# The 16 leftover product rows of CIN layer 1 as one stacked, rounded matmul

### Which function is being tuned?

```python
B, F, D = 512, 32, 32
e = stack([tbl_f[ids[:, f]] for f in range(32)], axis=1)          # (B, F, D), f32
# two layers of 128 channels; both see x0 = e
def cin(x0):
    prev, outs = x0, []
    for W in (filter_0, filter_1):                                # (1, F * M, 128)
        z = einsum('bhd,bmd->bhmd', x0, prev).reshape(B, F * M, D)  # M = 32, then 128
        cur = relu(einsum('bpd,pn->bnd', z, W[0]))
        prev = cur; outs.append(cur)
    return sum(concatenate(outs, axis=1), axis=-1)                # (B, 256)
h = concatenate([cin(e), dense_ctx], axis=1)                      # (B, 272)
y = relu(relu(h @ W_top1 + b_top1) @ W_top2 + b_top2) @ W_top3    # (B, 1)
```

### What does the change do?

The weights and the product rows of the fifth matmul are kept three times, in 96 partitions: w_few holds the rounded weights, the rounded weights again and the rest that rounding leaves; few holds the rounded product, the rest of the product and the rounded product again. One F32R matmul of 96 rows adds them up. ScalarE rounds (few_hi), VectorE takes the rest (few_lo). The product of this matmul moves to step 14, its rounding to 17, its rest to 20 and its matmul to 26; the four F32 products move from 14, 16, 18, 20 to 16, 18, 20, 22 and their matmuls from 16, 18, 20, 22 to 18, 20, 22, 24. The transfer for it is issued first instead of last. z1's semaphore counts four products, and a semaphore of its own counts the fifth. In the diff the declarations of the semaphores are left out.

```diff
@@ -55,6 +55,7 @@
 PER_STEP = HG * ED
 UNITS = G * PER_STEP
 J = 5
+FEW = 3 * F
 EARLY = 26
 GATHER_TILES = 8
 K1T = 3
...
@@ -64,8 +65,10 @@
 STAGE = 5
 X_T = 8
 X_REP = 9
-PRODUCT = [14, 16, 18, 20, 22]
-LAYER1 = [16, 18, 20, 22, 24]
+PRODUCT = [16, 18, 20, 22, 14]
+FEW_HI = 17
+FEW_LO = 20
+LAYER1 = [18, 20, 22, 24, 26]
 CUR1_HI = 27
 CUR1_LO = 28
 SUM1 = 30
...
@@ -136,6 +139,8 @@
         x_rep = sb("x_rep", [P, COLS])
         rolled = sb("rolled", [P, J, COLS])
         z1 = sb("z1", [P, J, COLS])
+        few = sb("few", [FEW, COLS], F32R)
+        w_few = sb("w_few", [FEW, N1], F32R)
         cur1_hi = sb("cur1_hi", [P, 2, COLS], F32R)
         cur1_lo = sb("cur1_lo", [P, 2, COLS], F32R)
         sum1 = sb("sum1", [P, BLOCKS, COLS])
...
@@ -275,18 +285,17 @@
             def shift(tile):
 
                 sp.wait_ge(s_x_rep, tile + 1)
+                if due(tile):
+                    sp.wait_ge(s_z_few, tile)
+                sp.dma_start(rolled[0:FEW, J - 1], x_rep[F // 2:F // 2 + FEW]).then_inc(
+                    s_rolled[J - 1], 16)
                 for j in range(J - 1):
                     if due(tile):
-                        sp.wait_ge(s_z1, J * (tile - 1) + j + 1)
+                        sp.wait_ge(s_z1, (J - 1) * (tile - 1) + j + 1)
                     for q in range(Q):
                         k = Q * j + q
                         sp.dma_start(rolled[F * q:F * (q + 1), j], x_rep[k:k + F]).then_inc(
                             s_rolled[j], 16)
-
-                if due(tile):
-                    sp.wait_ge(s_z1, J * tile)
-                sp.dma_start(rolled[0:3 * F, J - 1], x_rep[F // 2:F // 2 + 3 * F]).then_inc(
-                    s_rolled[J - 1], 16)
 
             shift(0)
             with sp.Fori(1, NT) as tile:
...
@@ -396,6 +405,8 @@
             for g in range(0, G, 2):
                 nc.scalar.activation(w2_hi[:, g:g + 2], w2[:, g:g + 2], ACT.Copy).then_inc(
                     s_w2_hi, 1)
+            act.wait_ge(s_w1, 1)
+            nc.scalar.activation(w_few[:], w1[0:FEW, J - 1], ACT.Copy).then_inc(s_w_few_hi, 1)
             act.wait_ge(s_dense_in, DENSE_IN)
             nc.scalar.activation(dense_f[:], dense[:], ACT.Copy).then_inc(s_dense_hi, 1)
             nc.scalar.activation(w_dense_f[:], w_dense[:], ACT.Copy).then_inc(s_dense_hi, 1)
...
@@ -420,9 +431,17 @@
 
                 act.wait_ge(s_x_t, tile + 1)
                 if due(tile):
-                    act.wait_ge(s_z1, J * tile)
+                    act.wait_ge(s_z_few, tile)
+                    act.wait_ge(s_z1, (J - 1) * tile)
                 nc.scalar.activation(x_rep[:], bank_of(par, X_T, "x_t")[:],
                                      ACT.Copy).then_inc(s_x_rep, 1)
+
+            def few_hi(tile):
+
+                act.wait_ge(s_z_few, tile + 1)
+                if due(tile):
+                    act.wait_ge(s_l1, J * tile)
+                nc.scalar.activation(few[:], z1[0:FEW, J - 1], ACT.Copy).then_inc(s_few_hi, 1)
 
             def relu_hi(tile, par):
                 act.wait_ge(s_l1, J * (tile + 1))
...
@@ -461,6 +480,8 @@
                             copy_scale(tile, its_pair, par)
                         for tile, _, par in layer1_work(pair, p, s, X_REP):
                             copy_x(tile, par)
+                        for tile, _, _ in layer1_work(pair, p, s, FEW_HI):
+                            few_hi(tile)
                         for tile, _, par in layer1_work(pair, p, s, CUR1_HI):
                             relu_hi(tile, par)
                         if live(2 * pair + p) and s % WAYS == 1:
...
@@ -489,7 +510,6 @@
         def _(dve):
             for part in (dense, w_dense, sum1, sum2_v, sum2_p):
                 nc.vector.memset(part[:], 0.0).then_inc(s_zeroed, 1)
-            nc.vector.memset(rolled[3 * F:, J - 1], 0.0).then_inc(s_zeroed, 1)
             dve.wait_ge(s_w1_in, 32)
             nc.vector.tensor_tensor(w1[:], w1[:], w1_back[:], ALU.add).then_inc(s_w1, 1)
             for n, g in enumerate(range(0, G, 2)):
...
@@ -505,15 +525,33 @@
             nc.vector.tensor_tensor(w_dense_f[2 * F:], w_dense[2 * F:],
                                     w_dense_f[2 * F:].bitcast(F32), ALU.subtract).then_inc(
                                         s_dense_f, 1)
-            dve.wait_ge(s_zeroed, 6)
+            dve.wait_ge(s_w_few_hi, 1)
+            nc.vector.tensor_tensor(w_few[2 * F:], w1[2 * F:FEW, J - 1],
+                                    w_few[2 * F:].bitcast(F32), ALU.subtract).then_inc(
+                                        s_w_few, 1)
+            dve.wait_ge(s_zeroed, 5)
 
             def product1(tile, j):
-                dve.wait_ge(s_rolled[j], 16 * (Q if j < J - 1 else 1) * (tile + 1))
-
+
+                if j == J - 1:
+                    dve.wait_ge(s_rolled[j], 16 * (tile + 1))
+                    if due(tile):
+                        dve.wait_ge(s_few_hi, tile)
+                    nc.vector.tensor_tensor(z1[0:FEW, j], rolled[0:FEW, j], x_rep[0:FEW],
+                                            ALU.mult).then_inc(s_z_few, 1)
+                    return
+                dve.wait_ge(s_rolled[j], 16 * Q * (tile + 1))
                 if due(tile):
                     dve.wait_ge(s_l1, J * (tile - 1) + j + 1)
                 nc.vector.tensor_tensor(z1[:, j], rolled[:, j], x_rep[:], ALU.mult).then_inc(
                     s_z1, 1)
+
+            def few_lo(tile):
+
+                dve.wait_ge(s_few_hi, tile + 1)
+                part = few[F:2 * F]
+                nc.vector.tensor_tensor(part, z1[F:2 * F, J - 1], part.bitcast(F32),
+                                        ALU.subtract).then_inc(s_few, 1)
 
             def relu_lo(tile, par):
...
@@ -603,6 +641,8 @@
                         for j in range(J):
                             for u, _, _ in layer1_work(pair, p, s, PRODUCT[j]):
                                 product1(u, j)
+                        for u, _, _ in layer1_work(pair, p, s, FEW_LO):
+                            few_lo(u)
                         for u, _, par in layer1_work(pair, p, s, CUR1_LO):
                             relu_lo(u, par)
                         for u, its_pair, _ in layer1_work(pair, p, s, SUM1):
...
@@ -630,6 +670,7 @@
         def _(pe):
             pe.wait_ge(s_ident, 16)
             pe.wait_ge(s_w1, 1)
+            pe.wait_ge(s_w_few, 1)
             pe.wait_ge(s_w2_lo, G // 2)
 
             def bank_free(tile, p, s, use):
...
@@ -665,11 +706,16 @@
 
             def layer1(tile, j):
 
-                pe.wait_ge(s_z1, J * tile + j + 1)
+                if j == J - 1:
+                    pe.wait_ge(s_few, tile + 1)
+                    nc.tensor.matmul(acc1[:], w_few[:], few[:], start=False, stop=True).then_inc(
+                        s_l1, 1)
+                    return
+                pe.wait_ge(s_z1, (J - 1) * tile + j + 1)
                 if j == 0 and due(tile):
                     pe.wait_ge(s_sum1, tile)
                 nc.tensor.matmul(acc1[:], w1[:, j], z1[:, j], start=j == 0,
-                                 stop=j == J - 1).then_inc(s_l1, 1)
+                                 stop=False).then_inc(s_l1, 1)
 
             def mix(tile, par, s):
...
@@ -761,7 +807,7 @@
         q, i = divmod(p, F)
         for j in range(J):
             k = Q * j + q if j < J - 1 else F // 2
-            if j == J - 1 and p >= F // 2:
+            if j == J - 1 and (q == 3 or i >= F // 2):
                 continue
             m = (i + k) % F
             forth[p, j] = i * F + m
```

More of the change, by code:

```diff
@@ L179, in tower @@
         s_w1 = sem("s_w1")
+        s_w_few_hi = sem("s_w_few_hi")
+        s_w_few = sem("s_w_few")
         s_zeroed = sem("s_zeroed")
@@ L188, in tower @@
         s_z1 = sem("s_z1")
+        s_z_few = sem("s_z_few")
+        s_few_hi = sem("s_few_hi")
+        s_few = sem("s_few")
         s_l1 = sem("s_l1")
```

### Where does the old version spend its time?

One profiled execution on the slowest core, in us unless ns is written; L12 is line 12 of the kernel. 1 busy time (PEld: TensorE's weight loads), 2 busy tenths in 40 slices (PEclk: granted clock), 3 DMA queues, 4 the chain that ended last, 5 costly groups with the idle time before them and its releaser, 6 DMA issues.

```text
span 977.3 us, 18038 instructions
## 1 busy us (share of the span) xinstructions
PE 903.6 (92%) x3574; PEld 657.5 (67%) x3574; DVE 770.2 (79%) x2356; ACT 640.6 (66%) x2191; POOL 758.5 (78%) x421
## 2 busy tenths in 40 slices
PE   0049999999999999999999999999999999999998
PEld 0017777777777777777677777777776777777674
DVE  4026988888888888888878888888978898887993
ACT  2016677677777677777677677767776667677573
POOL 7677877677788889888888888888876767767671
PEclk9989999999999999999999999999999999999999
DMA  5032112111111112222211112212111111111000
GB/s 179 12 88 58 43 41 52 52 51 51 44 42 41 40 48 54 53 54 53 53 32 41 40 50 53 54 53 54 44 39 33 39 50 51 51 51 47 5 1 1
DMA packets 34421, 46.33 MB, mean 47 GB/s; under 512 B 11393, under 2 KB 14209, under 8 KB 34274
## 3 DMA queue, kind: packets, MB, share of 16 engines
q1 hardware_dynamic: 30306, 44.02, 16.3%
q0 software_dynamic: 4096, 2.11, 1.6%
HBM read 6.23 MB, written 0.00 MB: 6 GB/s over the span
## 4 chain that ended last, share of the span: by engine, by line
PE 82%; DVE 8%; issue 4%; POOL 3%; SPq 1%; DMA 1%; DVEq 0%; ACT 0%; POOLq 0%
PE bank L684 22%; PE bank L686 22%; PE bank L685 22%; PE acc L671 14%; DVE acc_v L552 4%; POOL rows L306 3%; DVE z L515 2%; PE bank L662 2%; SPq L283 1%; PE bank L744 1%; DVE sum_v L249 0%; DVE sum L249 0%; DMA rolled<-x_rep 0%; DVE sums L617 0%; PE bank L739 0%
## 5 line engine op out<-in xcount | busy, mean ns | idle before, releaser
L334 POOL TENSOR_TENSOR acc_p<-acc_p,terms 128x1024 f32<-128x1024 f32 x223 | 550.4, 2468 | 155.6 <-ACT terms L451 152.7
L552 DVE SCALAR_TENSOR_TENSOR acc_v<-bank,scale,acc_v 128x128 f32<-128x128 f32 x1984 | 534.8, 340 | 129.7 <-PE bank L686 129.3
L451 ACT ACTIVATE terms<-bank,scale 128x128 f32<-128x128 f32 x1792 | 488.1, 383 | 205.4 <-PE bank L686 195.9
L684 PE MATMUL bank<-w_hi,cur_hi 128*128 128x512 f32 x1024 | 471.0, 460 | 3.0 <-DVE acc_v L552 3.0
L686 PE MATMUL bank<-w_hi,cur_lo 128*128 128x512 f32 x1024 | 406.1, 397 | 0.0
L685 PE MATMUL bank<-w_lo,cur_hi 128*128 128x512 f32 x1024 | 405.3, 396 | 0.0
L684 PEld LDWEIGHTS bank<-w_hi,cur_hi 128*128 128x128 f32 x1024 | 193.2, 189 | 86.9 <-DVE acc_v L552 39.0
L685 PEld LDWEIGHTS bank<-w_lo,cur_hi 128*128 128x128 f32 x1024 | 193.8, 189 | 76.2 <-issue 37.4
L686 PEld LDWEIGHTS bank<-w_hi,cur_lo 128*128 128x128 f32 x1024 | 193.2, 189 | 46.8
L671 PE MATMUL acc<-z,w 128*128 128x512 f32 x320 | 170.7, 616 | 19.6 <-DVE z L515 14.4
L515 DVE TENSOR_TENSOR z<-rolled,x_rep 128x512 f32<-128x512 f32 x160 | 142.1, 889 | 47.2 <-DMA rolled<-x_rep 45.3
(11 more groups left out here) (53 smaller groups left out, 177.1 us busy)
## 6 DMA issues: line engine op xcount, KB each, us to landing
rolled<-x_rep SPq DMA_DIRECT2D x512, 64.0 KB, 2.0
rolled<-x_rep SPq DMA_DIRECT2D x32, 192.0 KB, 2.5
w<-in_w SPq DMA_DIRECT2D x1, 2048.0 KB, 8.9
rows<-in_tbl,ids_sb POOLq DMA_INDIRECT x64, 2.5
w_top_sb<-in_w_top SPq DMA_DIRECT2D x2, 512.0 KB, 9.4
next_rows<-in_tbl,next_ids POOLq DMA_INDIRECT x64, 2.6
w<-in_w_forth SPq DMA_DIRECT2D x1, 320.0 KB, 3.7
w_back<-in_w_back SPq DMA_DIRECT2D x1, 320.0 KB, 4.2
```

The costliest lines, as they stand in the source:

```text
L334: nc.gpsimd.tensor_tensor(acc4_p[:, par], acc4_p[:, par], terms[:, place], ALU.add).then_inc(s_added_p, 1)
L451: last = nc.scalar.activation(dest[:, c, hh], bank[:, N2 * hh:N2 * (hh + 1)], ACT.Copy, scale=scale[:, par, h, d:d + 1])
L552: nc.vector.scalar_tensor_tensor(out=total, in0=src, scalar=x_h, in1=total, op0=ALU.mult, op1=ALU.add).then_inc(s_added_v, 1)
L684: nc.tensor.matmul(bank[:], hi, w2_hi[:, g], start=True, stop=False)
```

### What were the times without the change?

| | |
|---|---|
| median of 3 runs | 977.8 us (976.78 to 979.1) |
| profiled execution: own time / span | 979.53 us / 977.3 us |
| TensorE matmul busy | 903.6 us (92%) |
| VectorE busy | 770.2 us (79%) |
| GpSimd busy | 758.5 us (78%) |
| ScalarE busy | 640.6 us (66%) |
| granted TensorE clock, mean | 0.995 of full |
| chain that ended last | TensorE 82%, VectorE 8%, issue 4%, GpSimd 3% |
| layer-2 matmuls (L684, L685, L686) on that chain | 22% each |
| layer-1 matmuls (L671) on that chain | 14% |

### Did it help?

New time over old: 0.9898, so faster.

| | before | after |
|---|---|---|
| median | 977.96 us (4 runs) | 968.19 us (966.83 to 968.99, 4 runs) |
| ratio, 95% interval | | 0.9898 (0.9885 to 0.9910) |
| profiled execution: own time / span | 979.53 / 977.3 us | 966.83 / 964.6 us |

The change makes the kernel 1.0% faster, 9.8 us; 964 was forecast. The two traces show that it is made of other parts than the forecast had.

The account below looks back on a forecast made before the run. The prediction took TensorE's matmuls to bound the kernel: 977.8 - 19.8 (cheaper fifth matmul) + 6.4 (waits for the first F32 product) = 964.4 us. It predicted 964 us, between 957.5 and 971.

Parts of the forecast that it names:

- The fifth matmul costs 0.24 us in place of 0.86, saving 0.62 per tile on the path: Fifth layer-1 matmul on TensorE's chain: one F32R matmul replaces two F32 passes, 32 x 0.62 = 19.8 us saved at most.
- The start-up moves by less than 1 us: Start of the kernel: the change was expected to shift it by less than 1 us.
- The first F32 product has no lead left over its matmul: Product for step 18's matmul: TensorE waits about 0.2 us per tile, giving back 32 x 0.2 = 6.4 us.
- VectorE's own backlog: VectorE runs without a gap through eight accumulations ending at 517.7, then a product until 518.81, the slot step 18 needs.
- The added subtraction and copy cost almost nothing: Per tile one ScalarE copy and one VectorE subtraction, estimated 0.7 us each; idle time keeps either engine from becoming the bound.
- The backlog drains by step 24, banks stay free: Later products have more lead; VectorE's backlog is gone by step 24, where it has no product.
- The way to the slower side: VectorE's backlog plus step 20's subtraction holds banks; TensorE loses over 0.9 us per tile, about 987 us; slower given 0.05.

### Why was the prediction right in its total and wrong in its parts?

The main cause of the 9.8 us is not the cheaper matmul. Moving the first layer-1 matmul of the next tile from step 16 to 18 lets layer 2 start some 7 us earlier, and in the rest of the kernel most of what the cheaper matmul saves is lost in waits for one VectorE product: of 17.7 us saved in 29 tiles 3.3 are left. The 29 tiles are those between the transposes of tile 0 and of tile 29, and their waits are what they take beyond 29 times the shortest tile. That 964 lies near the measured 968.2 is luck: two steps missed by about as much, in opposite directions.

Either half of the change alone gives as much as both. With only the five F32 matmuls two steps later the kernel took 968.8 us, and with the stacked matmul but the old places 968.9. In the second the saving was not lost as far (8.0 of the 17.7 us left), and the start was as late as before.

- **The fifth matmul costs 0.24 us in place of 0.86, saving 0.62 per tile on the path.** Right. Where nothing holds TensorE up, a tile takes 26.57 us with the stacked matmul and 27.18 with the F32 one: 0.61.
- **The start-up moves by less than 1 us.** Wrong: it moved by some 7. The forecast followed the steady tile only. At the start TensorE stood 5.24 us before tile 1's first layer-1 matmul with tile 0's layer 2 queued behind it, whose operands were ready 3.9 us before that wait ended. After the change layer 2 begins 19.7 us after ScalarE's copy of the first gathered rows, where it began at 26.0. Moving all five F32 matmuls two steps later, with nothing else changed, took the kernel from 978.1 to 968.8 us by itself; with the rounded matmul at the old places the start was as late as before.
- **The first F32 product has no lead left over its matmul and costs about 0.2 us per tile, 6.4 us in all.** Right in its place and wrong in its size and its reason. The forecast put the product behind VectorE's own backlog and took it at the 0.98 us of one row, next to a row of 0.68 for the same operation. The 0.98 was itself a product that met a GpSimd addition; what it can meet was not asked. In the changed kernel the product takes 1.0 to 1.2 us in most tiles of the stretch from about 250 to 680 us, where GpSimd also gathers table rows. There the tile is 0.34 us longer than its shortest. Outside this stretch it takes about 2.77 us in every second tile:

```profile
722.37 2.14 DVE L590 SCALAR_TENSOR_TENSOR acc_v<-bank,scale,acc_v 128x128 f32<-128x128 f32 x8
724.51 2.36 POOL L343 TENSOR_TENSOR acc_p<-acc_p,terms 128x1024 f32<-128x1024 f32 x1 [0.40 <-ACT terms L470]
724.66 2.77 DVE L546 TENSOR_TENSOR z<-rolled,x_rep 128x512 f32<-128x512 f32 x1
...
727.48 1.12 PE L717 MATMUL acc<-z,w 128*128 128x512 f32 x2 [1.82 <-DVE z L546]
```

  This is the timeline of the changed kernel. The addition runs from 724.51 to 726.87; the product, issued 0.15 us after it, ends at 727.43, 0.56 after the addition, and TensorE stands 1.82 us. The 0.98 us product of the kernel before (517.83 to 518.81) starts during this GpSimd addition and also ends 0.55 us after it:

```profile
515.88 2.38 POOL L334 TENSOR_TENSOR acc_p<-acc_p,terms 128x1024 f32<-128x1024 f32 x1
```

  Before the change the product in this slot fed TensorE's second F32 matmul of the tile and not its first, which gave it about 0.9 us more lead: there such a meeting left TensorE idle for 0.9 us, and five such waits came between 90 and 900 us, against nine of up to 1.9 us after. Over 29 tiles the waits rose from 12.9 to 27.3 us, of which some 3 us are a slower clock in two tiles after such waits.
- **The cause of these waits is the long GpSimd additions.** With them cut to a quarter of their columns, and VectorE's list unchanged, the waits of the changed kernel fell from 27.3 to 1.8 us and its time to 939.0 us; those of the kernel before fell from 12.9 to zero and its time to 963.4. So without such meetings the change would be worth 24.4 us.
- **What the Trainium skill says of it.** "SBUF — State Buffer", section "Who interferes with whom", says that a VectorE instruction with both inputs in SBUF and a GpSimd instruction that reads SBUF use one shared read port, and that the later one stands still until the first is done. The rows above agree: the product, 0.68 us alone, ends 0.56 us after the addition. The accumulations of VectorE, which read one input from PSUM, take 339 ns each in the mean, and 341 with the additions cut short.
- **The added subtraction and copy cost almost nothing.** Borne out for the repeating tiles: with both left out, the fifth matmul in F32 on 32 partitions and all places kept, the kernel took 992.9 us, as that matmul makes every tile 1.0 us longer, but the waits per tile are the same (0.35 and 2.10 us over the shortest tile, against 0.34 and 2.09). The subtraction was priced at 0.7 us and takes 0.98 on average. For some 6 us of waits in the first tiles it stays open.
- **The backlog drains by step 24, banks stay free.** Nearly right. The way to the slower side, banks held for over 0.9 us per tile, did not come; its bank waits come to 4.0 us in four places, against 1.4 in three before.

The two misses nearly cancel: some 7 us gained at the start that were not reckoned, and 14 us of new waits in place of 6. This is why 964 us stands so near to 968.2. That the products' place mattered and not their cost is shown by the same operations with every F32 product two steps earlier and the stacked one behind them: 953.1 us.

### What carries over to other kernels?

When matmuls of a later tile move in an engine's list, look at the first tile too: an instruction that comes early in steady state may there hold up everything queued behind it. Cost a VectorE operation with two SBUF inputs by the longest GpSimd operation that it can meet, not by one row, above all where its reader is close. A shorter tile also changes which operations meet, so a saving on one engine can bring back waits that were not there: give each product a lead of a full GpSimd operation before taking work off TensorE. Here two steps more lead for the F32 products were worth 15 us.

### What did the runs show of the hardware?

TensorE's granted clock fell after two of six waits of 1.8 to 1.9 us. The changed kernel, by stretches (length, then busy time and count of each engine, granted clock, DMA):

```profile
836.00:838.00 2.00, 0.18 (x2) 0.06 (x1) 2.00 (x2) 1.62 (x7) 1.92 (x2) 1.00 0.00 0
838.00:842.00 4.00, 4.00 (x9) 2.65 (x10) 2.55 (x9) 0.00 (x0) 1.74 (x2) 0.57 0.00 0
842.00:846.00 4.00, 4.00 (x17) 2.90 (x16) 3.61 (x11) 3.19 (x9) 0.97 (x1) 1.00 0.00 0
```

TensorE was nearly idle from 836 to 838 (0.18 us busy of 2.00), then ran at 1.2 GHz for most of the next 4 us (mean granted clock 0.57), with 0.43 us per matmul on the chain in place of 0.24; that tile took 30.2 us and not 28.7. The other such wait ends at 181.87 us. Before the change no wait between 90 and 900 us was over 1.1 us. The F32 matmul of 32 partitions was the other surprise: 0.39 us more per tile than the one of 128, while the F32R matmul of 96 partitions cost its plain 0.24.
